# Attention values and denominators from one stream of 64x32 tiles, with the reciprocals spread by transfers

## The edit

For the first seven batches each head's values and denominator come from one matmul: its weights are 64 keys by 32 columns, 16 of values and 16 of ones, and eight such tiles (two halves of the rows, four groups of columns) write the even heads to one bank and the odd heads to another. Both banks are copied out. Transfers gather the denominators of 16 heads and 512 queries into 128 rows of 64, VectorE reciprocates them in one instruction, and transfers store them to DRAM and read them back, each repeated over 16 rows. Transfers also merge the odd heads' values with those of the even heads. The product with the values is made on GpSimd. The transposes of denominators and reciprocals go, and so does their spreading on ScalarE; the order of all engines in the loop is laid anew. The last batch keeps the earlier way.

```diff
     def _(sp):
...
+            def move_denominators(c, m):
+                sp.wait_ge(weighed_ready, 4 * c + 2 * m + 2)
+                wait(sp, rden_ready, c)
+                for q, side in enumerate((pv[c % 2], weighed)):
+                    sp.dma_start(den_rows[32 * (2 * m + q):32 * (2 * m + q + 1)],
+                                 side[DK - DK * q:P:32, m].rearrange("j (c t) -> j c t", c=8)).then_inc(den_moved[m], 16)
+
+            def merge_values(c, m):
+                sp.wait_ge(den_moved[m], 32 * (c + 1))
+                for j in range(PAIRS_PER_HALF):
+                    rows = slice(PAIR * j + DK, PAIR * (j + 1))
+                    sp.dma_start(pv[c % 2][rows, m], weighed[rows, m]).then_inc(pv_moved[m], 16)
+
+            def store_reciprocals(c):
+                sp.wait_ge(rden_ready, c + 1)
+                wait(sp, rden_loaded, 32 * c)
+                for m in range(HALVES):
+                    for q in range(2):
+                        heads = rden_dram[8 * m + q:8 * (m + 1):2].rearrange("j (c t) -> j c t", c=8)
+                        sp.dma_start(heads, rden_rows[32 * (2 * m + q):32 * (2 * m + q + 1)]).then_inc(rden_stored, 16)
+
+            def spread_reciprocals(c):
+                sp.wait_ge(rden_stored, 64 * (c + 1))
+                wait(sp, att_ready, 2 * c)
+                for m in range(HALVES):
+                    sp.dma_start(rden_wide[:, m], rden_dram[8 * m:8 * (m + 1)].unsqueeze(1).broadcast_to((8, DK, S))).then_inc(
+                        rden_loaded, 16)
+
+            load_mask(2)
+            for c in range(B - 1):
+                if has(c + 3):
+                    load_mask(c + 3)
+                move_denominators(c, 0)
+                move_denominators(c, 1)
+                merge_values(c, 0)
+                store_reciprocals(c)
+                merge_values(c, 1)
+                spread_reciprocals(c)
+                if has(c - 2):
+                    store(c - 2)
+            store(B - 3)
+            store(B - 2)
...
     def _(pool):
+            def attend(r, m):
+                wait(pool, rden_loaded, 32 * (r + 1))
+                wait(pool, pv_moved[m], 64 * (r + 1))
+                wait(pool, wo_done, 2 * r)
+                pool.tensor_tensor(att[:, m], rden_wide[:, m], pv[r % 2][:, m], ALU.mult).then_inc(att_ready, 1)
...
-            for i in range(-1, B):
+            first_deviation(2)
+            block_keys(1)
+            for i in range(B):
                 f, g, h, r, t = i + 1, i + 2, i + 3, i - 1, i - 2
+                if has(t):
+                    second_deviation(t)
+                if has(r):
+                    attend(r, 0)
+                    attend(r, 1)
                 if has(h):
-                    inverse_deviation(h, mv, vare, rstd, vare_done, rstd_done, mv_done)
+                    first_deviation(h)
                 if has(g):
-                    if g > 1:
-                        mask_bias_by_key(g)
-                if has(t - 1):
-                    output(t - 1, 0)
-                    output(t - 1, 1)
-                if has(f) and f > 0:
+                    mask_bias_by_key(g)
+                if has(f):
                     add_output_bias(f)
                 if has(g):
                     block_keys(g)
-                if has(r):
-                    inverse_deviation(r, mv2, vare2, rstd2, vare2_done, rstd2_done, mv2_done)
-            output(B - 3, 0)
-            output(B - 3, 1)
+                if has(t):
+                    output(t, 0)
+                    output(t, 1)
+            second_deviation(B - 2)
...
     def _(act):
+            def weighed_copy(c, m, q):
+                wait(act, w_done, 2 * c + m + 1)
+                if q == 0:
+                    wait(act, att_ready, 2 * c - 2)
+                    nc.scalar.activation(pv[c % 2][:, m], pv_ps[:, :], ACT.Copy).then_inc(weighed_ready, 1)
+                else:
+                    wait(act, pv_moved[m], 64 * c)
+                    nc.scalar.activation(weighed[:, m], den_ps[:, :], ACT.Copy).then_inc(weighed_ready, 1)
...
+            def values_with_ones(f):
                 wait(act, v_done, f + 1)
-                wait(act, pv_done, 4 * f - 4)
-                for h in range(2):
-                    ins = nc.scalar.activation(v_blk[f % 2][:].rearrange("p (g a d) -> p g a d", a=2, d=DK)[:, :, h],
-                                               front_ps[:, 0:D].rearrange("p (g a d) -> p g a d", a=2, d=DK)[:, :, h],
-                                               ACT.Copy, scale=own_key_half[:, h:h + 1])
+                wait(act, w_done, 2 * f - 2)
+                if f == 0:
+                    act.wait_ge(ones_ready, 1)
+                for q in range(2):
+                    rows = slice(KEYS * q, KEYS * (q + 1))
+                    ins = nc.scalar.activation(v_ones[f % 2][rows, :, DK * q:DK * (q + 1)],
+                                               front_ps[rows, 0:D].rearrange("p (g a d) -> p g a d", a=2, d=DK)[:, :, q],
+                                               ACT.Copy)
+                ins.then_inc(vblk_ready, 1)
...
-                c, f, g, r, t = i, i + 1, i + 2, i - 1, i - 2
+                c, f, g, t = i, i + 1, i + 2, i - 2
                 exp(c, 0)
                 exp(c, 1)
-                if has(r):
-                    spread_reciprocals(r, 0)
-                    spread_reciprocals(r, 1)
                 q_high(f, 1)
-                block_values(f)
                 key_pairs(f)
                 exp(c, 2)
+                exp(c, 3)
+                if f < B - 1:
+                    values_with_ones(f)
+                else:
+                    last_block_values()
+                if has(t):
+                    u_quantise(t)
+                weighed_copy(c, 0, 0)
+                weighed_copy(c, 0, 1)
                 if has(g):
                     z_high(g, 0)
-                exp(c, 3)
-                pv_copy(c, 0)
-                if has(t - 1):
-                    gate_y(t - 1, 0)
-                    gate_y(t - 1, 1)
+                if has(t):
+                    y_scale(t, 0)
+                weighed_copy(c, 1, 0)
                 if has(g):
                     z_high(g, 1)
                 if has(t):
-                    u_quantise(t)
-                den_copy(c)
+                    y_scale(t, 1)
+                weighed_copy(c, 1, 1)
                 shift_copy(f)
-                pv_copy(c, 1)
                 if has(t):
-                    y_scale(t, 0)
-                    y_scale(t, 1)
+                    gate_y(t, 0)
                 if has(g):
                     q_high(g, 0)
+                if has(t):
+                    gate_y(t, 1)
...
     def _(dve):
-            def reciprocals(r, ps):
-
-                wait(dve, dent_done, r + 1)
-                wait(dve, rdent_done, 2 * r)
-                src = ps.rearrange("p (t a b m h e) -> p t a b m h e", t=TILES, a=2, b=2, m=2, h=2)
+            def reciprocals(c):
+                for m in range(HALVES):
+                    wait(dve, den_moved[m], 32 * (c + 1))
+                wait(dve, rden_stored, 64 * c)
+                nc.vector.reciprocal(rden_rows[:], den_rows[:]).then_inc(rden_ready, 1)
+
-                ins.then_inc(rden_ready, 1)
-
-            def attend(r, m):
-                wait(dve, rdent_done, 2 * r + m + 1)
-                wait(dve, wo_done, 2 * r)
-                nc.vector.tensor_tensor(att[:, m], rear_ps[:, :], pv[r % 2][:, m], ALU.mult).then_inc(att_ready, 1)
...
                 c, f, g, h, r, t = i, i + 1, i + 2, i + 3, i - 1, i - 2
                 if has(h):
                     first_stats(h)
-                if has(t - 1):
-                    add_bias(t - 1, 1)
-                if has(r):
-                    reciprocals(r, rear_ps[:, :])
                 q_float(f, 1)
-                if has(r):
-                    attend(r, 0)
                 if has(t):
                     second_norm(t)
-                if has(r):
-                    attend(r, 1)
+                row_max(f, 0)
+                row_max(f, 1)
                 if has(g):
                     z_low(g, 0)
-                row_max(f, 0)
+                row_max(f, 2)
+                if has(t):
+                    add_bias(t, 0)
+                if has(g):
+                    z_low(g, 1)
+                row_max(f, 3)
+                split_max(f)
                 if has(r):
                     residual(r, 0)
-                row_max(f, 1)
+                    second_stats(r, 0)
+                if has(t):
+                    add_bias(t, 1)
                 if has(g):
-                    z_low(g, 1)
-                row_max(f, 2)
-                if has(r):
-                    residual(r, 1)
-                row_max(f, 3)
-                split_max(f)
+                    q_float(g, 0)
+                reciprocals(c)
                 if has(h):
                     first_norm(h)
                 if has(r):
```

(243 more changed lines are left out.)

20 lines of the change are left out of this document (12 added, 8 removed).

## The program it belongs to

```python
qh = split_heads(layernorm(x) @ Wq.T + bq)        # (8, 16, 512, 16)
kh = vh = split_heads(ctx @ Wq.T + bq)            # (8, 16, 64, 16)
scores = where(mask == 0, -1e9, qh @ kh.T / sqrt(16))
a = softmax(scores) @ vh                          # merged to (8, 512, 256)
x = x + tanh(g0) * (a @ Wo.T + bo)
u = layernorm(x).astype(bfloat16)
y = (fp8(u / s_in) @ fp8(W / s_k)) * (s_in * s_k)
out = x + tanh(g1) * (y.astype(bfloat16) + bias)
```

## Where the time went without the edit

| | |
|---|---|
| time, median of three | 229.45 us (228.82 to 230.11) |
| profiled execution | 228.82 us, span 227.0 us |
| granted TensorE clock, mean | 0.949 of full speed |
| TensorE busy | 189.2 us, 83% of the span |
| VectorE busy | 154.9 us, 68% |
| ScalarE busy | 114.5 us, 50% |
| GpSimd busy | 82.8 us, 36% |
| chain that ended last | TensorE 60%, VectorE 17%, ScalarE 9%, issue 9%, transfers 2% |
| GpSimd sum of 128x512 f32 (L360) | mean 1288 ns |
| VectorE attention product of 128x512 f32 (L679) | mean 690 ns |
| issue to landing of 128 KB of mask | 4.0 us, median |

### Profiler output for the unedited kernel

How to read it: one execution, slowest core, us unless ns; L and a number is a source line. 1 busy time by engine, 2 the same in 40 slices (tenths; PEclk the granted TensorE clock), 3 DMA queues, 4 the chain that set the end, 5 groups by cost and what they waited for, 6 DMA issues and landing times.

```text
span 227.0 us, 3679 instructions
## 1 busy us (share of the span) xinstructions
PE 189.2 (83%) x1272; PEld 102.2 (45%) x1272; DVE 154.9 (68%) x373; ACT 114.5 (50%) x187; POOL 82.8 (36%) x78
## 2 busy tenths in 40 slices
PE   0774769588999989999999999999999988895941
PEld 0342543143456445644555455536553633453810
DVE  2376889468648984997499759765955592438374
ACT  3033314362771385177727772767276646635462
POOL 0518221271253227122582267206620441042470
PEclk9999667889999999999999999999999999999695
DMA  6879700010001000000040004000200020020025
GB/s 202 249 217 361 179 2 0 3 46 0 3 1 46 3 0 0 0 4 0 3 139 0 3 1 139 6 0 0 95 0 0 0 95 0 0 95 0 7 88 185
DMA packets 11938, 12.33 MB, mean 54 GB/s; under 512 B 1168, under 2 KB 10640, under 8 KB 11920
## 3 DMA queue, kind: packets, MB, share of 16 engines
q1 hardware_dynamic: 11920, 12.10, 17.3%
HBM read 7.90 MB, written 4.19 MB: 53 GB/s over the span
## 4 chain that ended last, share of the span: by engine, by line
PE 60%; DVE 17%; issue 9%; ACT 9%; DMA 2%; POOL 1%; SPq 0%; ACTq 0%; DVEq 0%
PE rear_ps L982 10%; PE pv_ps L942 9%; PE score L924 7%; PE front_ps L869 4%; PE front_ps L858 4%; DVE negmax L651 4%; PE score L922 3%; PE rear_ps L970 3%; PE score L895 3%; PE score L845 3%; PE rear_ps L1002 3%; ACT probs L410 2%; PE score L901 2%; DMA ctxT<-in_ctx_t_dram 2%; PE score L1018 2%
## 5 line engine op out<-in xcount | busy, mean ns | idle before, releaser
L651 DVE TENSOR_REDUCE negmax<-score 128x16 f32<-128x1024 f32 x32 | 38.6, 1217 | 4.6 <-PE score L901 4.6
L410 ACT ACTIVATE probs<-score 128x1024 f32<-128x1024 f32 x32 | 31.8, 1023 | 15.4 <-PE score L927 15.4
L942 PE MATMUL pv_ps<-probs,v_blk 128*32 128x512 f32 x128 | 33.1, 603 | 0.5 <-ACT probs L410 0.5
L948 PE MATMUL den_ps<-probs,cf 128*32 128x512 f32 x128 | 33.1, 603 | 0.0
L360 POOL TENSOR_TENSOR x_all<-x_all,gated_y 128x512 f32<-128x512 f32 x14 | 17.7, 1288 | 31.9 <-ACT gated_y L488 31.9
L982 PE MATMUL rear_ps<-wo,att 128*128 128x256 f32 x112 | 27.9, 392 | 0.0
L322 POOL TENSOR_SCALAR mbias<-mask_ti 128x512 bf16<-128x512 int32 x8 | 15.5, 1943 | 31.2 <-PE score L927 29.6
L327 POOL TENSOR_SCALAR vare<-mv 128x4 f32<-128x4 f32 x15 | 3.9, 258 | 59.0 <-DVE mv L618 59.0
L639 DVE TENSOR_TENSOR z_lo<-front_ps,z_hi 128x512 fp32r<-128x512 f32 x16 | 11.0, 688 | 19.1 <-ACT z_hi L400 19.0
L614 DVE BATCH_NORM_STATS2 stats<-x_all 128x6 f32<-128x256 f32 x60 | 20.9, 410 | 4.3 <-DMA x_all<-in_x_dram 4.3
L982 PEld LDWEIGHTS rear_ps<-wo,att 128*128 128x128 f32 x112 | 20.1, 189 | 5.5 <-DVE att L679 0.8
(11 more groups left out here) (103 smaller groups left out, 344.2 us busy)
## 6 DMA issues: line engine op xcount, KB each, us to landing
out_dram<-x_all SPq DMA_DIRECT2D x7, 512.0 KB, 3.3
x_all<-in_x_dram SPq DMA_DIRECT2D x1, 2560.0 KB, 16.5
mask_ti<-in_mask_t_dram SPq DMA_DIRECT2D x16, 128.0 KB, 4.0
x_all<-in_x_dram SPq DMA_DIRECT2D x3, 512.0 KB, 7.6
ctxT<-in_ctx_t_dram SPq DMA_DIRECT2D x1, 512.0 KB, 5.2
out_dram<-x_all SPq DMA_DIRECT2D x2, 256.0 KB, 2.1
wq<-in_wq_t_dram SPq DMA_DIRECT2D x1, 256.0 KB, 3.8
wo<-in_wo_t_dram SPq DMA_DIRECT2D x1, 256.0 KB, 6.5
```

Source lines behind the costliest of these rows:

```text
L410: nc.scalar.activation(probs[:, 2 * g:2 * g + 2], score[g % 2][:, :].rearrange("p (a s) -> p a s", a=2), ACT.Exp, scale=float(DK) ** -0.5) ...
L651: nc.vector.tensor_reduce(negmax[:, n], score[n % 2][:, :].rearrange("p (h j) -> p h j", h=H), AX_X, ALU.max, negate=True).then_inc(max_do ...
L942: mm(pv_ps[32 * j:32 * j + 32, :], v_blk[p][:, 32 * pair:32 * pair + 32], probs[:, pair], start=True, stop=True)
L948: ins = mm(den_ps[32 * jd:32 * jd + 32, :], den_w[:, m], probs[:, pair], start=(m == 0), stop=(m == 1))
```

## Measured

Run time went up by 0.91%.

The changed kernel takes 231.55 us (median of eight, 230.21 to 234.6) where the kernel before takes 229.56: the ratio is 1.0091, 95% interval 1.0054 to 1.0129, so 0.9% slower. The forecast was 218 us, range 206 to 231.

A forecast was written before the change was run, and what follows sets the result against it. The prediction took TensorE as the steady loop's limit (busy 23.93 of 24.50 us), with a score loop closing behind it. It counted 1.5 us saved in each of seven batches, 10.5 us, plus about 1 us in the tail: 229.45 - 11.5 = 218 us, range 206 to 231.

The forecast's parts named there:

- how little work TensorE would have left: TensorE, steady loop: weighing saves 2.0 us a batch, dropped transposes 2.1 us, so work falls from 22.35 to about 18.2 us.
- the loop behind it: Score buffers through exponentials, maxima and split maximum to the next batch: laid out at 20.5 to 21.5 us a batch.
- GpSimd gains two products of about 1.3 us and has the room: GpSimd, each batch: it takes on two products of about 1.3 us and was said to have room for them.
- The rival named beforehand: VectorE held 3 us at the new reciprocal by late denominators: 1.5 us lost a batch, about 238 us; chance of slower 0.18.
- most of a batch to hide in: Reciprocals' round trip, from copy to product on GpSimd: claimed to have most of a batch to hide in.
- the tail: The part behind the seven batches: claimed to save about 1 us.
- at most 28: TensorE's work: the claimed upper limit, in us, of its fall over seven batches.

## Looking back

### Why the prediction was wrong

**What was right: how little work TensorE would have left.** The forecast had one weighing group of eight 64x32 matmuls take about 1.0 us and a batch leave TensorE about 18.2 us of work. In the changed kernel a group takes 1.04 us from start to start (115.55 to 116.59), and a short pass holds 18.30 us. The saving is smaller than forecast all the same, 3.5 us a batch instead of 4.1: the 22.35 us that it was taken from are the length of a pass, of which TensorE worked 21.77.

**What came out near the forecast: the loop behind it.** A batch was laid out at 20.5 to 21.5 us, through scores, exponentials, maxima and the split maximum. The short full passes took 19.7 and 20.2 us; with one-input instructions of the same length on GpSimd the four steady full passes took 19.5 to 20.2, and all seven passes 20.7 on average ((180.02 - 35.01) / 7), since the first two take 23.4 each. That this loop is what sets the 20 us was argued; no run tested it.

**The step that failed: "GpSimd gains two products of about 1.3 us and has the room."** The products take 1.28 us, and by its busy time GpSimd has room (44% busy). But its instructions are not free for VectorE. A GpSimd sum or product of two tensors held up VectorE's casts, bf16 sums and f32 normalisations until it ended: the cast that begins the split of the maximum takes 0.29 us alone and up to 1.83 us beside the output bias, and all four long casts end 0.15 or 0.16 us behind the GpSimd instruction that they began in. The product waits 57.3 us in all for the reciprocals, and the output bias, blocked keys and last sums stand behind it in GpSimd's order, so they slide onto the split maximum, the bf16 sums and the next normalisation. TensorE waits for what those feed (2.26 us for the split maximum in one long pass), and passes of 24 to 26 us alternate with passes of 19 to 20. **This is the main cause of the outcome: with the second inputs of GpSimd's instructions taken away, GpSimd as busy as before (102.2 us for 102.0) and the reciprocals' round trip through DRAM untouched, the kernel takes 220.87 us, ratio 0.9619 (0.9577 to 0.9661) to the kernel before, against 1.0091 for the change; the difference is 10.8 us of the 13.6 that part the forecast from the measured time.** VectorE shows the time directly: it is busy for 161.7 us in the changed kernel and for 150.1 without the second inputs. And the two long passes go from 26.1 and 24.0 us to 20.1 each.

The Trainium skill has a rule for this, on the page "SBUF — State Buffer", section "SBUF: two separate sides": GpSimd and VectorE share a port pair as an exclusive lock, held for a whole instruction, between a GpSimd instruction and a VectorE instruction that runs in a two-port mode or has two inputs in SBUF. The traces agree for GpSimd instructions with two inputs (1.83 us of cast for 0.29); they don't for those with one, inside which the cast took 0.29 to 0.67 us, and there the measurement decides. In which mode the casts and normalisations run, no run here shows.

**The rival named beforehand.** It had VectorE stand at the new reciprocal for denominators that land late. No wait is recorded before that reciprocal. The late landing shows two steps later, at GpSimd's product, and mainly by what it pushes back: in the steady loop the landing sets when GpSimd runs, the second input turns that into time, and with either taken away full passes take 19.4 to 20.2 us. But "most of a batch to hide in", as the forecast had it for the round trip, was not enough everywhere. With one-input instructions and the round trip in place TensorE still stood 3.4 us for the product in the second pass, and the seven passes took 145.0 us; with the two-input instructions in place and the round trip left out they took 139.1. In total the two kernels are level all the same (220.87 us, and 220.61 without the round trip, ratio 0.9649): without it the products fall on a normalisation that TensorE waits for in the tail, which took 44.3 us instead of 40.1.

**A smaller miss: the tail.** It was to save 1 us; from the last pass's start to the end it takes 40.8 us, and 38.7 before. TensorE's order puts the transposes of a normalised tile ahead of the last batch's first weighing, and there it stands 2.95 us. With one input on GpSimd it stands 2.9 us too, and the tail takes 40.1 us. So the hold-up is 0.7 us of this, and the other 2.4 us (1 forecast as saved, 1.4 lost) are put down to the new order, which no run changed.

**Two sums of the forecast** are off by a little: seven batches at 4.1 us are 28.7 us, not "at most 28", and a loss of 1.5 us in each of seven batches, with the 1 us of the tail, gives 239 us for the rival, not 238. Neither enters the 218.

**What stays open.** How much of the long passes is due to the clock was not isolated: in a long pass TensorE's clock fell to half for about 3 us (below), in the short pass after it the clock stayed at 1.00. TensorE's 147 matmuls were busy for 19.7 us in each long pass and 18.3 in a short one, so by estimate about 3 of the 9.9 us that those two passes lost came by way of the clock, behind TensorE's waits.

### What to carry to other kernels

Before moving work to GpSimd because it is idle, ask what VectorE runs at that moment: a two-tensor instruction there held casts and bf16 sums here until it ended (1.83 us for 0.29), and it cost time where TensorE was waiting for what they feed. In an engine with a fixed order, put work that is ready ahead of an instruction that waits for a transfer; moving the mask and the output bias ahead of the product here brought the ratio to the kernel before from 1.0091 to 0.9776. And when means of one line grow between two traces (0.41 to 0.73 us) with the same shape, look at what runs beside the long ones.

### What the runs showed of the hardware beyond that

TensorE's granted clock fell behind a pause. In the long pass TensorE was busy for 0.54 of 3.60 us, and soon after, the granted clock of a stretch of 2.9 us was 0.50, the 1.2 GHz level, with TensorE busy throughout; before the change the clock was 1.00 from 59 to 190 us. Stretches of the kernel after:

```profile
107.00:110.60 3.60, 0.54 (x10) 0.21 (x3) 2.58 (x10) 2.25 (x5) 0.42 (x1) 1.00 0.58 167
...
112.60:115.50 2.90, 2.90 (x17) 1.79 (x16) 1.68 (x2) 1.86 (x4) 2.31 (x2) 0.50 0.27 98
```

Small transfers took long to issue: four stores of 8 KB took SyncE's queue 2.57 us, and from the first issue of the spread to the product it released, 6.57 us went by (131.14 to 137.71).

```profile
125.97 2.57 SPq L330 DMA_DIRECT2D rden_scratch<-rden_rows  x4
...
131.14 1.35 SPq L336 DMA_DIRECT2D rden_wide<-rden_scratch  x2
```
